# A quantised feed-forward inside a four-block chain: bias, Gelu, passes and down product arranged otherwise, and the norm's Exp behind its own Ln

## The chip, the cores and the metric

One Trainium2 chip, 8 cores on two dies. Each core runs the same program on the whole batch, rolled so that its own sequence comes first, and writes its own sequence at the end. The metric is the device time of one execution in microseconds, that of the slowest core; lower is better.

## The reference

`x` has 8 sequences of 256 tokens of 128 features. Eight gated branches are added to it one after the other: an attention with bias, a mixture of experts, an alignment by dynamic time warping, a feed-forward with quantised weights and activations (the subject here), an attention, a second quantised feed-forward, an attention, and a stack of six local layers. Each branch reads a layer norm of `x`:

```python
def _layernorm(x, axis=-1, eps=1e-05):
    m = jnp.mean(x, axis=axis, keepdims=True)
    v = jnp.var(x, axis=axis, keepdims=True)
    return (x - m) / jnp.sqrt(v + eps)
```

The branch that changes is the fourth, 128 features to 512 and back:

```python
    def rmsnorm(x):
        return x * jax.lax.rsqrt(jnp.mean(x * x, axis=-1, keepdims=True) + EPS)
    def act_quant(x):
        scale = 127.0 / jnp.clip(jnp.max(jnp.abs(x), axis=-1, keepdims=True), 1e-05)
        q = jnp.clip(jnp.round(x * scale), -128.0, 127.0) / scale
        return x + jax.lax.stop_gradient(q - x)
    def weight_quant(w):
        scale = 1.0 / jnp.clip(jnp.mean(jnp.abs(w)), 1e-05)
        q = jnp.clip(jnp.round(w * scale), -1.0, 1.0) / scale
        return w + jax.lax.stop_gradient(q - w)
    def bitlinear(x, w, b):
        return jnp.einsum('bsd,fd->bsf', act_quant(rmsnorm(x)), weight_quant(w)) + b
    h = bitlinear(x, w1, b1)
    h = jax.nn.gelu(h, approximate=False)
    return bitlinear(h, w2, b2)
...
x = x + jnp.tanh(g_ffn[1]) * _L1_ffn_ref(_layernorm(x, axis=-1), ...)
```

## The kernel before

The program is written by hand for five engines: TensorE (PE), VectorE (DVE), ScalarE (ACT), GpSimd (POOL) and the DMA queue (SP). Each engine has a list of instructions in program order, and semaphores hold them together (`wait_ge`, `then_inc`). Nothing is scheduled by a tool: what stands first in an engine's list runs first, and an instruction that waits holds back all behind it.

`x` lies in SBUF with features in partitions, 2048 columns for the tokens, in four chunks (`NC`) of 512 (`CH`). A chunk has four tiles (`NT`) of 128 tokens, 16 tiles in all.

The layer norm is `ln_pe`, `ln_act`, `ln_dve` (lines 243 to 283). For each chunk PE multiplies by a centring matrix (L248), ACT squares (L258), PE averages (L251), ACT takes Ln (L261) and Exp with scale -0.5 (L264), and DVE multiplies (L269). ACT's list is skewed: in step c it has the Square of chunk c, the Ln of chunk c-1 and the Exp of chunk c-2. Eight norms have four chunks; the later ones have one.

The feed-forward is `f1_pe`, `f1_act`, `f1_dve` (lines 1198 to 1402). It has these stages.

Statistics: PE turns the four normed chunks so that tokens are in partitions (L1203), ACT copies and squares them (L1270, L1272), DVE takes the largest magnitude and the sum of squares of each token (L1335, L1338), ACT the root by Ln and Exp (L1274, L1276), DVE the scales, 16 columns wide (`quant_scale`, L1343 to L1348): `scale`, `deq`.

Quantising: for all four chunks ahead of anything else DVE multiplies each tile by its token factors (L1354), adds and subtracts a large constant that rounds (L1357), and clips to bf16 (L1358). PE turns them back (L1213), ACT copies (L1280).

Up loop, 16 tiles: PE makes a tile of 128 tokens by 512 hidden values in one of four PSUM banks (L1222), DVE multiplies by `deq` and adds the bias row, out of PSUM into `big` (L1362), ACT takes Gelu in place (L1288) and, a tile later, the Square with a sum (L1293), DVE the largest magnitude (L1366). PE may write a bank again once DVE has emptied it (`f1_h`). A table load (L1295), the last Square, Ln, Exp and the scales again follow.

Down part, four chunks: DVE quantises a chunk of four tiles in three passes (four of L1375, L1378 over 2048 columns, L1379), PE turns 16 blocks (L1238), ACT copies 2048 columns of bf16 (L1309), PE multiplies with tokens in partitions, four tiles by four slices (L1248), DVE dequantises and adds the bias in four pieces (L1387), PE turns the result back to features in partitions (L1257), DVE adds it to `x` with the gate (L1393). DVE's list in step c has the quantising of chunk c, the dequantising of c-1 and the residual of c-2.

POOL has nothing to do between the alignment before and L2490, an addition of a column to `x` after the following norm has read it. The next stage is the norm of the attention (L248 from 408.08 us on).

## Time and profile before

| | us |
|---|---|
| median of three executions | 863.86 |
| lowest, highest | 863.36, 898.42 |
| the profiled execution | 862.16 |
| span of the profiled execution, slowest core | 860.4 |
| spans of its eight cores | 854.9 to 860.4 |
| PE busy | 636.0 |
| DVE busy | 600.2 |
| ACT busy | 479.5 |
| POOL busy | 279.7 |

The span runs from the first to the last instruction; the time of the execution is 1.8 us longer. Busy times are of the slowest core, and the engines work side by side, so they don't add up to the span. All times of single instructions below are counted from the start of that span. The granted clock of PE has two levels here, shown as 0.50 (1.2 GHz) and 1.00 (2.4 GHz), with values between where a stretch has both.

### The profile page before, as it was taken

How to read it: one execution, taken by the hardware profiler on the slowest of the kernel's cores; microseconds unless marked ns; L12 is line 12 of the kernel's file. 1: busy time of each engine (PE TensorE's matmuls, PEld its weight loads, DVE VectorE, ACT ScalarE, POOL GpSimd, SP SyncE). 2: the span in 40 equal slices, each digit the busy share in tenths (PEclk: the TensorE clock that was granted, in tenths of full speed). 3: DMA queues.
4: the chain of work that ended last, by engine and by line, in shares of the span. 5: the costliest groups of instructions: out<-in, count | busy, mean ns of one | idle time of the engine just before them, and what ended most of it. 6: DMA issues, size and time to landing. Idle time of an engine off the chain costs nothing.

```text
span 860.4 us, 13383 instructions; the slowest of 8 cores (854.9 to 860.4 us)
## 1 busy us (share of the span) xinstructions
PE 636.0 (74%) x4846; PEld 393.9 (46%) x4846; DVE 600.2 (70%) x1268; ACT 479.5 (56%) x829; POOL 279.7 (33%) x243
## 2 busy tenths in 40 slices
PE   5698898959950026416889753579999999999995
PEld 2455343434320023116355321257777777777774
DVE  2786464964258886987457459378888888888883
ACT  3377646601360015653679355147777787777774
POOL 0465000571220000000556113155555554555550
PEclk9799999979985559555879877599999999999997
DMA  7296000000100000000000120121321404141010
GB/s 197 90 275 194 1 0 1 0 0 1 49 14 27 16 3 1 0 0 1 1 1 2 37 87 0 45 98 35 106 88 45 145 21 161 32 162 32 21 34 22
DMA packets 13280, 43.99 MB, mean 51 GB/s; under 512 B 3888, under 2 KB 5280, under 8 KB 10912
## 3 DMA queue, kind: packets, MB, share of 16 engines
q1 hardware_dynamic: 11088, 31.63, 12.2%
q10 hardware_dynamic: 2128, 11.52, 3.9%
q8 instruction: 39, 0.64, 0.3%
q14 instruction: 25, 0.20, 0.1%
HBM read 33.12 MB, written 0.13 MB: 39 GB/s over the span
## 4 chain that ended last, share of the span: by engine, by line
PE 56%; DVE 23%; ACT 12%; issue 5%; DMA 2%; POOL 1%; ACTq 0%; DVEq 0%; SPq 0%
PE ps L1712 5%; PE ps L248 4%; PE ps L357 3%; PE ps L1776 3%; PE ps L1811 3%; PE ps L1748 3%; PE ps L364 3%; PE ps L1836 2%; PE ps L251 2%; PE ps L1859 2%; PE ps L1816 2%; PE ps L1756 2%; PE ps L1804 2%; DVE big L1043 2%; PE ps L680 2%
## 5 line engine op out<-in xcount | busy, mean ns | idle before, releaser
L469 POOL TENSOR_TENSOR scratch<-scratch,small 128x1024 f32<-128x1024 f32 x32 | 60.8, 1902 | 45.7 <-DVE small L524 45.7
L2138 POOL TENSOR_TENSOR scratch<-big 128x512 f32<-128x512 f32 x24 | 35.9, 1498 | 102.0 <-issue 92.7
L2490 POOL TENSOR_SCALAR x<-x,small 128x512 f32<-128x512 f32 x4 | 6.2, 1563 | 169.0 <-PE ps L248 169.0
L269 DVE TENSOR_TENSOR xn<-ps,scratch 128x512 f32<-128x512 f32 (+1 forms) x33 | 22.1, 681 | 53.0 <-ACT scratch L264 52.9
L258 ACT ACTIVATE scratch<-ps 128x512 f32<-128x512 f32 (+1 forms) x34 | 19.8, 582 | 66.7 <-PE ps L248 66.7
L1712 PE MATMUL ps<-big 128*128 128x128 f32 x384 | 51.3, 284 | 2.3 <-ACT big L1954 2.2
L1712 PEld LDWEIGHTS ps<-big 128*128 128x128 f32 x384 | 47.9, 197 | 10.3 <-issue 9.0
L524 DVE TENSOR_REDUCE small<-scratch 128x16 f32<-128x1024 f32 x32 | 39.0, 1219 | 15.9 <-ACT scratch L447 15.2
L357 PE MATMUL ps<-constants,scratch 128*128 128x128 f32 x256 | 39.3, 302 | 11.9 <-ACT scratch L418 10.2
L248 PE MATMUL ps<-x,constants 128*128 128x512 f32 (+1 forms) x52 | 33.0, 738 | 16.6 <-DMA constants<-constants_d 10.5
L2158 POOL TENSOR_TENSOR big<-scratch 128x512 f32<-128x512 f32 x24 | 37.0, 1542 | 24.7 <-DVE scratch L2242 24.7
L413 ACT ACTIVATE big<-ps 128x1024 f32<-128x1024 f32 x32 | 32.8, 1025 | 21.8 <-PE ps L357 21.7
L357 PEld LDWEIGHTS ps<-constants,scratch 128*128 128x128 f32 x256 | 30.9, 154 | 26.2 <-ACT scratch L418 22.6
L1748 PE MATMUL ps<-big 64*64 64x96 f32 x768 | 42.1, 249 | 0.0
L418 ACT ACTIVATE scratch<-scratch 128x1024 f32<-128x1024 f32 x32 | 33.6, 1049 | 9.4 <-POOL scratch L469 9.4
L1748 PEld LDWEIGHTS ps<-big 64*64 64x64 f32 x768 | 33.1, 132 | 11.3 <-issue 11.3
L251 PE MATMUL ps<-scratch,constants 128*128 128x512 f32 (+1 forms) x68 | 36.9, 626 | 1.5 <-ACT scratch L258 0.9
L721 POOL TENSOR_TENSOR big<-big 128x512 f32<-128x512 f32 x8 | 10.5, 1310 | 79.4 <-ACT big L709 79.4
L2151 POOL TENSOR_TENSOR scratch<-scratch 128x512 f32<-128x512 f32 x24 | 34.6, 1442 | 1.9
L909 PE MATMUL ps<-small,constants 64*32 64x1 f32 x4 | 0.4, 193 | 44.8 <-DVE small L1060 44.8
L715 ACT ACTIVATE scratch<-ps 128x512 f32<-128x512 f32 (+1 forms) x10 | 6.0, 596 | 45.7 <-PE ps L639 42.8
L347 PE MATMUL ps<-scratch,big 32*128 32x256 f32 x256 | 25.7, 473 | 6.9 <-DVE scratch L519 4.5
(385 smaller groups left out, 1909.2 us busy)
## 6 DMA issues: line engine op xcount, KB each, us to landing
big<-local_attn ACTq DMA_DIRECT2D x4, 2050.0 KB, 7.8
big<-fside SPq DMA_DIRECT2D x8, 1024.0 KB, 8.1
xn<-y SPq DMA_DIRECT2D x24, 192.0 KB, 2.6
big<-local_attn SPq DMA_DIRECT2D x2, 2050.0 KB, 8.3
big<-y SPq DMA_DIRECT2D x24, 128.0 KB, 2.5
weights<-weights_d SPq DMA_DIRECT2D x1, 2164.0 KB, 14.4
big<-local_ffn ACTq DMA_DIRECT2D x4, 537.5 KB, 4.4
constants<-constants_d SPq DMA_DIRECT2D x1, 1356.5 KB, 13.7
```

The costliest lines, as they stand in the source:

```text
L248: nc.tensor.matmul(bank(c)[:, 0:w], C("centre"), part(src, c, w), start=True, stop=True).then_inc(sem("ln_centred"), 1)
L251: nc.tensor.matmul(bank(n + c - 1)[:, 0:w], C("mean"), part(sc2, c - 1, w), start=True, stop=True)\
L357: ins = nc.tensor.transpose(bank(TURN_BANK + a // 4)[:, a % 4 * P:(a % 4 + 1) * P], prob[j % 3][:, a * P:(a + 1) * P], ident)
L413: nc.scalar.activation(probT[b % 2][:, :, t, :], bank(TURN_BANK, 2).rearrange("p (a q) -> p a q", a=H // 2), ACT.Copy)\
L418: nc.scalar.activation(prob[j % 3], prob[j % 3], ACT.Exp).then_inc(sem("at_exp"), 1)
L469: nc.gpsimd.tensor_tensor(by_head(prob[j % 3]), by_head(prob[j % 3]), per_head(mx[j % 2]), ALU.subtract)\
L524: nc.vector.tensor_reduce(mx[j % 2].rearrange("p (r h) -> p r h", r=4), by_head(prob[j % 3]), AX.X, ALU.max)\
L1712: ins = nc.tensor.matmul(out[:, h * BT:(h + 1) * BT], LA(l, name)[:, at:at + P], xs[l % 2][:, WIN + blk * BT:WIN + (blk + 1) * BT], start= ...
L1748: ins = nc.tensor.matmul(bank(5)[rows, g * GK:(g + 1) * GK], q_rot[k % 2][rows, at:at + GQ], k_rot[rows, quad * PH + b * 2 + g // BG, firs ...
L2138: nc.gpsimd.tensor_tensor(by_pair(uq), by_pair(q_sw), shared_table(1, blk), ALU.mult).then_inc(sem("lo_uq"), 1)
L2151: nc.gpsimd.tensor_tensor(tk, tk, uk, ALU.add).then_inc(sem("lo_ka"), 1)
L2158: nc.gpsimd.tensor_tensor(q_rot[k % 2], tq, rq, ALU.mult).then_inc(sem("lo_qbd1"), 1)
```

## The change

1. `ln_act`: the Exp of a chunk follows the Ln of the same chunk; there are n+1 steps instead of n+2.
2. Bias by a product: POOL makes a diagonal matrix per token tile that holds `back` (the scale over the mean weight) in `spread_out`, and PE multiplies it with the bias rows in f32 into the bank, ahead of the bf16 product. Gelu then reads PSUM itself with `deq` as its scale; DVE's dequantising pass of the up loop is gone, and PE may write a bank again after Gelu (`f1_g`).
3. Squares of seven of 16 tiles (`ON_DVE`) go from ACT to DVE, as a product with a sum.
4. Quantising: root and scale are one factor (`rs`), the rounding constant is added in the same pass, the lower clip is gone and the upper one is one pass with the subtraction: two passes instead of three. Chunks 2 and 3 are quantised inside the up loop, behind the maxima of tiles 0 and 2. In the down part the fourth tile's pass is made by ACT (`scaled`).
5. Down product by channels: the weights are the stationary side, 512 tokens move; the result has features in partitions, in two banks in turn, and nothing is turned back. The token factors `deq2` come as rows: POOL makes diagonals, PE multiplies a matrix of ones with them (`scales`), ACT copies the bank, DVE multiplies (`residual`). ACT copies the turned blocks in two halves, and the product waits for each half by itself.
6. The down bias, times the gate, is added to `x` by POOL after the norm has read `x`.

The core of the diff:

```diff
@@ ln_act
-            for c in range(n + 2):
+            for c in range(n + 1):
...
-                if c > 1:
-                    act.wait_ge(sem("ln_log"), base + c - 1)
-                    nc.scalar.activation(part(sc2, c - 2, w), part(sc2, c - 2, w), ACT.Exp, scale=-0.5).then_inc(sem("ln_rstd"), 1)
+                    act.wait_ge(sem("ln_log"), base + c)
+                    nc.scalar.activation(part(sc2, c - 1, w), part(sc2, c - 1, w), ACT.Exp, scale=-0.5).then_inc(sem("ln_rstd"), 1)
@@ f1_pe, up
+                    if t == 0:
+                        pe.wait_ge(*need("f1_diag", c + 1))
                     if c > 0:
-                        pe.wait_ge(sem("f1_h"), k - NT + 1)
-                    nc.tensor.matmul(bank(UP_BANKS[t]), part(q1t, k, P), w1q, start=True, stop=True).then_inc(sem("f1_up"), 1)
+                        pe.wait_ge(sem("f1_g"), k - NT + 1)
+                    nc.tensor.matmul(bank(UP_BANKS[t]), spread_out[:, k, :], W("f1_b1"), start=True, stop=False)
+                    nc.tensor.matmul(bank(UP_BANKS[t]), part(q1t, k, P), w1q, start=False, stop=True).then_inc(sem("f1_up"), 1)
@@ f1_pe, down
+            def scales(c):
+                pe.wait_ge(*need("f1_diag2", c + 1))
...
+                for t in range(NT):
+                    ins = nc.tensor.matmul(bank(2 + c % 2)[:, t * P:(t + 1) * P], C("ones"), spread_out[:, NT * c + t, :], start=True, stop=True)
+                ins.then_inc(sem("f1_yT"), 1)
...
+                for j in range(FJ):
+                    if j % 2 == 0:
+                        pe.wait_ge(sem("f1_q2T_saved"), 2 * c + 1 + j // 2)
+                    ins = nc.tensor.matmul(bank(6 + c % 2), w2q[:, j * P:(j + 1) * P], part(q2t[c % 2], j), start=(j == 0), stop=(j == FJ - 1))
...
+            hidden_back(0)
+            for c in range(NC):
+                scales(c)
+                if c + 1 < NC:
+                    hidden_back(c + 1)
+                down(c)
@@ f1_pool, new
+            def spread(c, values):
+                return nc.gpsimd.tensor_tensor(spread_out[:, NT * c:NT * c + NT, :], ident.unsqueeze(1).broadcast_to([P, NT, P]),
+                                               values[:, NT * c:NT * c + NT].unsqueeze(2).broadcast_to([P, NT, P]), ALU.mult)
+            pool.wait_ge(*need("f1_back", 1))
+            for c in range(NC):
+                spread(c, f1s["back"]).then_inc(sem("f1_diag"), 1)
+            for c in range(NC):
+                pool.wait_ge(sem("ln_centred"), 5 * NC + c + 1)
+                nc.gpsimd.tensor_scalar(part(x, c), part(x, c), gated_b2, None, ALU.add).then_inc(sem("f1_x"), 1)
+            pool.wait_ge(*need("f1_deqd", 1))
+            pool.wait_ge(sem("f1_up"), TILES)
+            for c in range(NC):
+                spread(c, f1s["deq2"]).then_inc(sem("f1_diag2"), 1)
@@ f1_act
+            for k in range(TILES):
+                act.wait_ge(sem("f1_up"), k + 1)
+                nc.scalar.activation(hg[:, k, :], bank(UP_BANKS[k % NT]), ACT.Gelu, scale=f1s["deq"][:, k:k + 1]).then_inc(sem("f1_g"), 1)
+                if k > 0 and k - 1 not in ON_DVE:
+                    square(k - 1)
...
+                for half in range(2):
+                    nc.scalar.activation(q2t[c % 2][:, half * 2 * CH:(half + 1) * 2 * CH], bank(first + half).bitcast(BF16), ACT.Copy)\
+                        .then_inc(sem("f1_q2T_saved"), 1)
...
+                nc.scalar.activation(yt[c % 2][:], bank(2 + c % 2), ACT.Copy).then_inc(sem("f1_rows"), 1)
@@ f1_dve
+            def quantise_tokens(c):
                 for k in range(NT * c, NT * c + NT):
...
+                    ins = nc.vector.tensor_scalar(part(xt, k, P), part(xt, k, P), f1s["rs"][:, k:k + 1], ROUND, ALU.mult, ALU.add)
                 step(ins)
...
+                nc.vector.tensor_scalar(part(q1, c), part(xt, c), ROUND + 127.0, ROUND, ALU.min, ALU.subtract).then_inc(sem("f1_q"), 1)
...
+            quantise_tokens(0)
+            quantise_tokens(1)
...
+                    nc.vector.scalar_tensor_tensor(big[:, W_TMP:W_TMP + CH], hg[:, k, :], 1.0, hg[:, k, :], ALU.mult, ALU.mult,
+                                                   accum_out=f1s["ms2"][:, k:k + 1]).then_inc(sem("f1_ms2d"), 1)
...
+                nc.vector.tensor_tensor(yt[c % 2][:], bank(6 + c % 2), yt[c % 2][:], ALU.mult).then_inc(sem("f1_y"), 1)
...
+                nc.vector.scalar_tensor_tensor(x[:, cols(c)], yt[c % 2][:], tg[:, 5:6], x[:, cols(c)], ALU.mult, ALU.add)\
+                    .then_inc(sem("x_f1"), 1)
```

ACT's list in the norm ahead of the feed-forward, before. L258 is the Square, L261 the Ln, L264 the Exp.

```order
L258 ACTIVATE scratch<-ps 128x512 x2
L261 ACTIVATE scratch<-ps,constants 128x512
L258 ACTIVATE scratch<-ps 128x512
L261 ACTIVATE scratch<-ps,constants 128x512
L264 ACTIVATE scratch<-scratch 128x512
L258 ACTIVATE scratch<-ps 128x512
L261 ACTIVATE scratch<-ps,constants 128x512
L264 ACTIVATE scratch<-scratch 128x512
L261 ACTIVATE scratch<-ps,constants 128x512
L264 ACTIVATE scratch<-scratch 128x512 x2
```

The same place with the change; L259 is the Square, L262 the Ln, L264 the Exp.

```order
L259 ACTIVATE scratch<-ps 128x512 x2
L262 ACTIVATE scratch<-ps,constants 128x512
L264 ACTIVATE scratch<-scratch 128x512
L259 ACTIVATE scratch<-ps 128x512
L262 ACTIVATE scratch<-ps,constants 128x512
L264 ACTIVATE scratch<-scratch 128x512
L259 ACTIVATE scratch<-ps 128x512
L262 ACTIVATE scratch<-ps,constants 128x512
L264 ACTIVATE scratch<-scratch 128x512
L262 ACTIVATE scratch<-ps,constants 128x512
L264 ACTIVATE scratch<-scratch 128x512
```

Each Exp has moved up to its Ln, ahead of the next chunk's Square.

POOL's list from the end of the alignment (L983) to the attention (L459), with the change. L1277 are the diagonals, L1285 the addition to `x`; before, L2490 (now L2535) followed L983 at once.

```order
L983 MEMSET big 128x3525
L1277 TENSOR_TENSOR scratch<-constants,small 128x512 x4
L1285 TENSOR_SCALAR x<-x,small 128x512 x4
L1277 TENSOR_TENSOR scratch<-constants,small 128x512 x4
L2535 TENSOR_SCALAR x<-x,small 128x512 x4
L459 TENSOR_TENSOR scratch<-centred,constants 128x256 x2
```

Twelve operations now stand in a list that was empty in this stage.

PE's list in the down part, before: L1238 turns the hidden values, L1248 is the product, L1257 turns the result back.

```order
L1238 MATMUL ps<-identity_bf,big 128x128 x16
L1248 MATMUL ps<-quantised,big 128x128 x16
L1238 MATMUL ps<-identity_bf,big 128x128 x16
L1248 MATMUL ps<-quantised,big 128x128 x16
L1257 MATMUL ps<-constants,rstd 128x128 x4
```

And with the change: L1245 turns the hidden values, L1255 makes the factor rows, L1264 is the product.

```order
L1245 MATMUL ps<-identity_bf,big 128x128 x16
L1255 MATMUL ps<-scratch,constants 128x128 x4
L1245 MATMUL ps<-identity_bf,big 128x128 x16
L1264 MATMUL ps<-big,quantised 128x512 x4
L1255 MATMUL ps<-scratch,constants 128x128 x4
```

The turning of the next chunk now stands ahead of the product of a chunk, and the product has four instructions instead of 16.

## Rows read from the trace of the kernel before

**Rows 1.** The page: the chain that ended last, by engine.
```profile
PE 56%; DVE 23%; ACT 12%; issue 5%; DMA 2%; POOL 1%; ACTq 0%; DVEq 0%; SPq 0%
```
**Rows 2.** Windows: length, busy PE, PEld, DVE, ACT, POOL, PE's clock, DMA share, GB/s.
```profile
328.13:345.67 17.54, 10.02 (x32) 4.55 (x32) 12.11 (x24) 12.07 (x22) 0.00 (x0) 0.88 0.00 0
345.67:353.47 7.80, 3.33 (x16) 1.68 (x16) 7.53 (x25) 2.48 (x3) 0.00 (x0) 0.50 0.00 1
353.47:373.81 20.34, 7.68 (x16) 1.69 (x16) 20.20 (x33) 19.34 (x49) 0.00 (x0) 0.50 0.00 0
377.99:408.29 30.30, 17.26 (x145) 15.44 (x146) 23.50 (x43) 8.79 (x5) 0.00 (x0) 0.56 0.00 1
```
**Rows 3.** Timeline of the norm ahead of it: start, length, engine, line, what.
```profile
331.60 0.69 ACT L261 ACTIVATE scratch<-ps,constants 128x512 f32<-128x512 f32 x1 [0.26 <-PE ps L251]
...
333.90 0.62 ACT L264 ACTIVATE scratch<-scratch 128x512 f32<-128x512 f32 x1
...
336.81 1.14 ACT L264 ACTIVATE scratch<-scratch 128x512 f32<-128x512 f32 x2
```
**Rows 4.** Timeline: a norm that feeds the next, and after the last.
```profile
138.54 0.54 DVE L282 TENSOR_SCALAR xn<-xn,weights 128x512 f32<-128x512 f32 x1
...
139.92 3.87 PE L248 MATMUL ps<-x,constants 128*128 128x512 f32 x4 [2.07 <-DVE x L2522]
...
505.25 0.37 PE L1446 MATMUL ps<-constants,small 128*1 128x128 f32 x1 [4.97 <-DVE small L1548]
```
**Rows 5.** Timeline: scales of the tokens and the quantising of the first two chunks.
```profile
344.19 0.18 DVE L1343 TENSOR_TENSOR small<-small 128x16 f32<-128x16 f32 x1 [0.69 <-ACT small L1276]
...
345.67 1.12 DVE L1354 TENSOR_SCALAR big<-big,small 128x128 f32<-128x128 f32 x4
...
347.28 0.43 DVE L1358 TENSOR_SCALAR big<-big 128x512 bf16<-128x512 f32 x1
```
**Rows 6.** Timeline, POOL and DVE at once; POOL alone; POOL adding to x.
```profile
516.83 1.39 POOL L1507 TENSOR_TENSOR big<-y,scratch 88x512 f32<-88x512 f32 x1 [1.23 <-ACT y L1501]
517.13 1.37 DVE L1512 TENSOR_SCALAR scratch<-scratch 128x512 f32<-128x512 f32 x1
...
235.35 1.04 POOL L980 TENSOR_TENSOR y<-ctx_tokens 128x512 f32<-128x512 f32 x1
...
410.18 6.19 POOL L2490 TENSOR_SCALAR x<-x,small 128x512 f32<-128x512 f32 x4 [169.03 <-PE ps L248]
```
**Rows 7.** A group by line, 329 to 412 us: count, busy, mean ns, idle.
```profile
L1366 DVE TENSOR_REDUCE small<-big 128x1 f32<-128x512 f32 x16 | 10.8, 677 | 0.1
```
**Rows 8.** Timeline of PE: bf16 products at 1.2 GHz, f32 products at 2.4 GHz.
```profile
350.11 1.91 PE L1222 MATMUL ps<-quantised,big 128*128 128x512 bf16 x4
...
332.26 1.02 PE L251 MATMUL ps<-scratch,constants 128*128 128x512 f32 x2
...
333.12 1.02 PE L248 MATMUL ps<-x,constants 128*128 128x512 f32 x2
```
**Rows 9.** Windows: PE goes on without a break, and the clock rises.
```profile
408.00:410.00 2.00, 2.00 (x5) 0.97 (x4) 1.26 (x4) 0.00 (x0) 0.00 (x0) 0.54 0.00 0
410.00:412.00 2.00, 2.00 (x5) 0.70 (x5) 1.53 (x1) 1.35 (x3) 1.82 (x2) 1.00 0.00 0
```
**Rows 10.** One line of DVE with two SBUF operands: durations min/median/max.
```profile
L2522 DVE SCALAR_TENSOR_TENSOR x<-xn,tanh_gates,x x4: 750/750/752, 139.1 to 144.0; 128x512 f32<-128x512 f32 x4
```
**Rows 11.** Timeline of the down product: one chunk, and the end of the stage.
```profile
377.99 1.92 DVE L1375 TENSOR_SCALAR big<-big,small 128x512 f32<-128x512 f32 x4
...
381.20 1.23 DVE L1379 TENSOR_SCALAR big<-big 128x2048 bf16<-128x2048 f32 x1
...
382.48 1.89 PE L1238 MATMUL ps<-identity_bf,big 128*128 128x128 bf16 x16 [14.30 <-DVE big L1379]
384.40 1.88 ACT L1309 ACTIVATE big<-ps 128x2048 bf16<-128x2048 bf16 x1 [7.99 <-PE ps L1238]
...
408.08 2.77 PE L248 MATMUL ps<-x,constants 128*128 128x512 f32 x4
```

More of the change, by code:

```diff
@@ L1182, in build @@
         yt = [rstd, lnv]
+        spread_out = sc1[:].rearrange("p (t f) -> p t f", t=TILES)
+        ON_DVE = 3, 5, 7, 9, 11, 13, 15
         UP_BANKS = 2, 3, 6, 7
-        Q2T_BANKS = 0, 6
+        Q2T_BANKS = 0, 4
         f1s = {n: small[:, 16 * i:16 * i + TILES] for i, n in enumerate(
             ("ms", "mx", "r", "ln", "mr", "rec", "scale", "deq", "ms2", "mx2", "r2", "ln2", "mr2", "rec2", "scale2", "deq2"))}
+        f1s["rs"], f1s["rs2"], f1s["back"] = (small[:, 768 + 16 * i:768 + 16 * i + TILES] for i in range(3))
+        gated_b2, round_col = small[:, 820:821], small[:, 821:822]
         f1w = {n: small[:, 300 + 2 * i:301 + 2 * i] for i, n in enumerate(("abs1", "abs2", "mean1", "mean2", "inv1", "inv2"))}
@@ L1295, in f1_act, with square @@
-            act.preload_act_table_set(LN_EXP)
-            act.wait_ge(sem("f1_g"), TILES)
-            act.wait_ge(sem("f1_ms2"), TILES - 4)
-            nc.scalar.activation(part(sc2, (TILES - 1) % 4), hg[:, TILES - 1, :], ACT.Square,
-                                 accum_out=f1s["ms2"][:, TILES - 1:TILES]).then_inc(sem("f1_ms2"), 1)
-            act.wait_ge(sem("f1_ms2"), TILES)
+            def square(k):
+                done = k - sum(j < k for j in ON_DVE)
+                act.wait_ge(sem("f1_g"), k + 1)
+                if done > 3:
+                    act.wait_ge(sem("f1_ms2"), done - 3)
+                nc.scalar.activation(part(sc2, done % 4), hg[:, k, :], ACT.Square, accum_out=f1s["ms2"][:, k:k + 1])\
+                    .then_inc(sem("f1_ms2"), 1)
@@ new lines, in f1_act @@
+            act.preload_act_table(ACT.Gelu)
+            save_tokens(0)
+            save_tokens(1)
+            for k in range(TILES):
[3 more added lines that the diff above has]
+                    square(k - 1)
+                if k in (3, 7):
+                    save_tokens(k // NT + 2)
+            act.preload_act_table_set(LN_EXP)
@@ L1350, in f1_dve @@
+            nc.vector.tensor_scalar(gated_b2, W("f1_b2"), tg[:, 5:6], None, ALU.mult)
             dve.wait_ge(sem("f1_r"), 1)
             quant_scale("")
-            for c in range(NC):
+            nc.vector.tensor_scalar(f1s["back"], f1s["scale"], f1w["inv1"], None, ALU.mult).then_inc(sem("f1_back"), 1)
+            step(nc.vector.reciprocal(f1s["deq"], f1s["scale"]))
+            step(nc.vector.tensor_scalar(f1s["deq"], f1s["deq"], f1w["mean1"], None, ALU.mult))
+            def quantise_tokens(c):
@@ L1382, in dequantise @@
                 dve.wait_ge(sem("f1_down"), c + 1)
[L1383 to L1393 removed]
+                dve.wait_ge(*need("f1_rows", c + 1))
@@ L2599 @@
     put("f1_b1", rows(a["L1_ffn_b1"]))
-    put("f1_b2", rows(a["L1_ffn_b2"]))
+    put("f1_b2", col(a["L1_ffn_b2"]))
     for s, src, o in (("a2", "L2_xattn_", "bp"), ("a3", "L3_xattn_", "bo")):
```

127 lines of the change are left out of this document (51 added, 76 removed).

## The prediction

> **What bounds the kernel now.** I read the page's chain first: PE carries 56% of it, DVE 23%, ACT 12% [rows 1]. The change sits in one of eight stages, so shares of the whole say little; next came windows over that stage [rows 2], from its norm (328.13) to the next norm's first product (408.29), 80.2 us. There PE is not the bound. While the tokens are quantised DVE is busy 7.53 of 7.80 us. In the up loop DVE is busy 20.20 and ACT 19.34 of 20.34 us and PE only 7.68, at half clock. In the down part DVE works 23.50, PE 17.26 and ACT 8.79 of 30.30 us: a chain that goes from engine to engine. POOL does nothing in any of these windows. The timelines [rows 3 to 6, 11] then give the single steps. The sum is made against the profiled execution, 862.16 us, whose span is 860.4; the median of the three runs, 863.86, lies 1.7 above it, and I carry that over.
>
> **Norm roots follow logs.** ACT now issues Exp right behind its own Ln. Today chunk 0 has its Ln at 331.60 and its Exp at 333.90, behind a Square and the next Ln [rows 3]. Behind its Ln (0.69) it starts at 332.31, 1.6 us earlier. The last Exp gains little: today two Exps stand at the end, 1.14 us together; with one moved ahead, it saves 0.52, but the third and fourth Squares and the last Ln behind them come 0.15 to 0.3 later. I take 0.24 to 0.34 for a reader of the last chunk. The norm's length therefore falls only where a reader starts on chunk 0 and runs on. That is so in two places. The norm with affine and residual (DVE from 138.54) feeds the next norm chunk by chunk: PE waited 2.07 us and had fallen to half clock, its four pieces taking 3.87 us [rows 4]; 1.6 us go, and about half a microsecond of slow clock. Before the second quantised stage DVE alternates products and maxima up to 505.25 [rows 4]: 1.3. The others: 0.3, 0.24 and 0.3 saved, and about 0.15 and 0.1 lost where PE runs through and the last Square is late. Sum outside this stage: 2.1 + 1.3 + 0.84 - 0.25 = 4.0 saved. Inside, 0.34 more.
>
> **Quantising the tokens.** DVE loses the middle pass: per chunk four small passes (1.12) and one large (0.43) stay, 1.55 instead of 1.98 [rows 5], and only chunks 0 and 1 come ahead of the up loop. Ahead of them stand two extra operations of 16 columns (rs, back), 0.2 each. Alone, DVE would hand over chunk 1 at 345.67 - 0.34 + 0.4 + 3.1 = 348.8, and PE would begin the up loop at 349.3, where DVE began today's at 353.47 [rows 2].
> But POOL wakes on "back" at about 345.2 with four diagonal spreads and four additions to x, and POOL and DVE take turns. The rows: with POOL's L1507 running from 516.83 to 518.22, a DVE pass of SBUF data that needs 0.43 (the same shape, L1358) started at 517.13 and took 1.37, ending 0.28 after POOL [rows 5, 6]. A spread is bounded by 1.04 (L980) and 1.39 (L1507); I take 1.15. An addition to x is 1.56 (6.19 for four, less the tail, L2490). With turns of about 0.1 between, POOL is done 4 x 1.15 + 4 x 1.56 + 0.8 = 11.6 after 345.2, at 356.8, and DVE gets one pass per POOL operation. It has eleven to do before the hand-over, so eight stall: chunk 1 is ready at 357.7, PE begins at 358.3. No row shows an addition to x against a DVE pass (at 410.18 DVE had no such pass): it costs between 0 (then the hand-over is at 352.5, rival 2) and its full 1.56; I take the full, by the only POOL rows that meet DVE.
> The Trainium skill says the same of every POOL access: GPSIMD Engine Reference, section 8, has it share its SBUF interfaces with VectorE, in contention with DVE instructions in a 2-port mode or with two SBUF inputs. No run here yet shows it for a one-input operation.
>
> **The up loop.** PE now does two products per tile. The f32 one is two pieces, 0.86 us at 2.4 GHz (332.26 to 333.12) and 1.71 at 1.2; the bf16 one 0.43 at 1.2 (1.91 less its 0.2 tail, over four) and 0.22 at 2.4 [rows 8]. So 1.08 or 2.14 a tile. DVE has 16 maxima of 0.60 (0.68 with overlap), seven squares of 0.75 [rows 7, 10] and two quantisings: 9.6 + 5.3 + 3.1 = 18.0. ACT: 16 Gelus at 0.52 and nine squares at 0.61, 13.8, against 19.34 today. PE becomes the bound: 17.3, two rows of transposes 0.6, and a slow start. With PE idle before, the clock stands at 1.2 GHz. In the next norm PE was busy 2.00 of 2.00 us in two windows that follow each other, and the clock went from 0.54 in the one to 1.00 in the other [rows 9]. I put the first 3.5 us of the loop at half speed, so 1.75 are lost: 19.65. PE ends at 377.9; Gelu, last maximum, last square (0.2 + 0.65 + 0.6 + 0.83): 380.2; table load hidden behind the square; Ln, Exp, hand-over 0.7: 380.85. Scales take 1.5 as now: quantising of the hidden values starts at 382.4 instead of 377.99, 4.4 late.
> For DVE's squares the Vector Engine (DVE) Microarchitecture Reference of the Trainium skill, section 7, warns that this form with two SBUF sources that aren't bf16 runs at half throughput. The trace disagrees for the same form without accumulator: L2522 reads two f32 SBUF operands at 0.75 [rows 10], full rate. By the page the seven squares would cost 3.7 more; the sum stays with the row, and the rule is rival 5.
>
> **The down part.** Today quantising chunk 0 takes 4 x 0.48, 1.23 and 1.23, 4.4 us; PE transposes for 1.89, ACT copies for 1.88, PE multiplies for 1.9 [rows 11]. After: three passes and one of 1.23 on DVE, 2.7, the fourth pass on ACT; ACT's copy in halves (1.03 each), so the product starts a half earlier; dequantising is one product of 512 columns (0.69) instead of four pieces, and the four transposes back are gone from PE; four f32 products for the factor rows come in (1.71 at 1.2 GHz). But POOL's four spreads start with the first pass and stall four DVE passes: chunk 0 is ready at 387.6 (5.2 instead of 2.7 after the start), chunk 1 at 391.1. From there DVE and PE alternate, since the program places each chunk's product behind the next chunk's transposes and DVE's residual behind the next quantising: 2.7 + (transposes and product: 1.9 at 2.4 GHz, 3.6 at 1.2) + 1.4, 6.0 to 7.7 us a turn, two turns and a last product. At mixed clock (this stretch now shows 0.56 [rows 2]) PE ends at 410.0, all fast 406.5, all slow 413.5. Today the next norm starts at 408.29: 1.7 late.
>
> **Waits that are added.** DVE's large pass waits for ACT's fourth pass, which starts with the first of DVE's and takes 0.65: over before DVE is there. PE's f32 products wait for POOL: in the up loop only the first spread counts, done by 346.5, before chunk 0 is quantised; in the down part it is done at 383.8 and PE comes to it at 389.4, with the next chunk's transposes queued behind. The residual waits for the factor rows that ACT copied, which PE makes ahead of the product, and for x, shifted by 357. None of these ends last.
>
> **Sum.** 862.16 + 1.7 - 4.0 = 859.9, plus 1.7 to the median: 861.6. Its own range 857 to 867. A difference under 2% (17.3 us) is about what a measurement of this kernel can't tell from none.
>
> **Rivals.**
> 1. Slower: the clock never rises in the up loop, since DVE and ACT break PE's work into pieces as now (half clock for the whole 20 us [rows 2]). Then 16 x 2.14 + 1.2 = 35.4 instead of 19.65, 15.8 more: 877.4. It decides if PE is still at 1.2 GHz after the fourth tile. Against: at 2.14 a tile PE never waits for Gelu, and such f32 work raised the clock [rows 9].
> 2. The additions to x don't stall DVE. Hand-over 5.2 earlier, all else behind it too: 856.4.
> 3. Little contention: POOL slips between DVE's passes. Hand-over at 348.8 saves 8.9 against my sum; in the down part chunks 0 and 1 come 2.5 and 3.3 earlier, of which PE's slow first turn leaves some 1.5: 851.2. For it: DVE's small passes last 0.28, POOL has to catch a gap. Against: [rows 6]. With the down part all at 2.4 GHz, 847; under 846.6 only with a further gain.
> 4. The norms give nothing, because the reader of the last chunk sets each of them: 861.6 + 4.0 = 865.6. For it: 0.24 is all that the last Exp gains. Against: [rows 4].
> 5. The squares at half rate: DVE needs 18.0 + 3.7 = 21.7, over PE's 19.65, 2.0 more: 863.6.
>
> **How the numbers follow.** Forecast 0.46, rival 1 0.08, rival 2 0.16, rival 3 0.16, rival 4 0.09, rival 5 0.05. From 848 to 869 the range holds all but rival 1 and the tails of 3. Faster by over 2% needs rival 3 with fast clock and more: 0.07. Slower by over 2% (over 881) needs rival 1 together with 4 and a slow down part: 0.03. Within 2%: 0.90.
>
> **What would show it.** In the new profile: the DVE passes ahead of the up loop have durations of 1 to 1.6 us under POOL's (right), or all stay near 0.3 (rival 3); granted clock 1.00 in most of the up loop, 17 to 20 us long, tiles 1.08 apart; ACT and DVE with idle time in it, ended by PE; the down part 24 to 31 us; the stage, norm to norm, near 81.9 us against 80.2. Exp 0.7 behind its Ln in all norms. The forecast is wrong if the stage is under 76 us or over 86, or if the other norms give under 2 us.

## The result, and the profile after

The changed kernel takes 0.9857 of the time before, with a 95% interval of 0.9833 to 0.9881: some 12.3 us less than 863.86, or 851.5. The profiled execution took 851.93 us with a span of 850.1. The forecast was 861.6. Some executions of either kernel are longer because TensorE's clock is cut on a die or a pair of cores (a granted clock of 0.81 through the mixture of experts makes it 97 us instead of 88); the comparison leaves the longest out, and the tables below take the median of eight cores.

The chain that ended last in the kernel after, by engine, from the page (answers to [rows 1]):

```profile
PE 57%; DVE 23%; ACT 12%; issue 5%; POOL 1%; DMA 1%; ACTq 0%; DVEq 0%; SPq 0%
```

It says as little as before. Stage by stage the gain is plain. A stage is counted from the first centring product of its norm to that of the next.

| us, median of 8 cores | before | after |
|---|---|---|
| norm that feeds the next norm | 9.53 | 7.96 |
| mixture of experts | 90.57 | 88.24 |
| alignment | 98.19 | 97.62 |
| the quantised feed-forward | 79.45 | 73.94 |
| attention behind it | 80.63 | 82.00 |
| second quantised feed-forward | 48.44 | 46.73 |
| span | 858.0 | 848.4 |

Windows of the stage after, core 0 (columns as in [rows 2]): scales and quantising of two chunks; the up loop, to the end of the last Gelu; the down part.

```profile
342.83:350.69 7.86, 0.59 (x4) 0.35 (x4) 7.72 (x13) 0.74 (x2) 7.55 (x7) 0.50 0.00 1
351.16:371.25 20.09, 19.09 (x56) 8.39 (x56) 15.62 (x37) 16.46 (x36) 2.50 (x2) 0.93 0.00 0
375.38:400.06 24.68, 14.30 (x111) 11.96 (x113) 17.14 (x23) 12.73 (x16) 5.54 (x4) 0.74 0.00 1
```

In the norm ahead of it (timeline, answers to [rows 3]) each Exp now starts 0.72 behind its own Ln:

```profile
329.49 0.69 ACT L262 ACTIVATE scratch<-ps,constants 128x512 f32<-128x512 f32 x1 [0.26 <-PE ps L252]
330.21 0.63 ACT L264 ACTIVATE scratch<-scratch 128x512 f32<-128x512 f32 x1
```

and the norm that feeds the next (answers to [rows 4]) has PE's pieces two by two at full clock, after short waits, instead of 3.87 in one slow run after 2.07:

```profile
140.03 1.12 PE L249 MATMUL ps<-x,constants 128*128 128x512 f32 x2 [0.36 <-DVE x L2567]
...
141.87 1.12 PE L249 MATMUL ps<-x,constants 128*128 128x512 f32 x2 [0.72 <-DVE x L2567]
```

PE is busy 19.09 of 20.09 us in the up loop, where it was 7.68 of 20.34. The down part is 24.7 us instead of 30.3 on the core of [rows 2]; before, it was 28.6 to 30.1 over the eight cores, counted to the next norm. In the first window DVE is still busy nearly all the time. What it does there beside POOL, in the timeline (this answers to [rows 5]):

```profile
343.14 4.03 POOL L1277 TENSOR_TENSOR scratch<-constants,small 128x512 f32<-128x512 f32 x4 [104.38 <-DVE small L1395]
343.25 0.96 DVE L1397 TENSOR_SCALAR small<-small 128x16 f32<-128x16 f32 x1
344.25 3.67 DVE L1401 TENSOR_SCALAR big<-big,small 128x128 f32<-128x128 f32 x4
347.16 6.50 POOL L1285 TENSOR_SCALAR x<-x,small 128x512 f32<-128x512 f32 x4
347.95 0.43 DVE L1403 TENSOR_SCALAR big<-big 128x512 bf16<-128x512 f32 x1
348.30 1.51 DVE L1401 TENSOR_SCALAR big<-big,small 128x128 f32<-128x128 f32 x4
349.84 0.85 DVE L1403 TENSOR_SCALAR big<-big 128x512 bf16<-128x512 f32 x1
```

Here an operation of 16 columns takes 0.96 us, its like before it 0.23; the first four passes take 3.67. The operation of 16 columns and three of the passes (1.02, 1.08 and 1.08 us each) lie under the four diagonals (L1277), the fourth pass (0.74) already under the first addition to `x` (L1285). Under the additions the next four take 1.51. Without POOL beside it a single pass takes 0.28 (e4).

DVE in the up loop, groups by line (answers to [rows 7, 10]; the maxima wait 4.9 us in all for Gelu, the squares for nothing):

```profile
L1409 DVE TENSOR_REDUCE small<-big 128x1 f32<-128x512 f32 x16 | 10.8, 683 | 4.9 <-ACT big L1319 4.8
...
L1417 DVE SCALAR_TENSOR_TENSOR big<-big 128x512 f32<-128x512 f32 x7 | 4.8, 680 | 0.0
```

The timeline of the down part's first turn (answers to [rows 11]):

```profile
375.38 2.84 DVE L1428 TENSOR_SCALAR big<-big,small 128x512 f32<-128x512 f32 x3
375.56 5.54 POOL L1277 TENSOR_TENSOR scratch<-constants,small 128x512 f32<-128x512 f32 x4 [21.90 <-DVE small L1423]
378.25 1.95 DVE L1431 TENSOR_SCALAR big<-big 128x2048 bf16<-128x2048 f32 x1
380.12 2.05 DVE L1428 TENSOR_SCALAR big<-big,small 128x512 f32<-128x512 f32 x3
380.26 1.89 PE L1245 MATMUL ps<-identity_bf,big 128*128 128x128 bf16 x16 [9.73 <-DVE big L1431]
381.94 2.02 PE L1255 MATMUL ps<-scratch,constants 128*128 128x128 f32 x8
382.20 1.23 DVE L1431 TENSOR_SCALAR big<-big 128x2048 bf16<-128x2048 f32 x1
383.75 1.51 PE L1245 MATMUL ps<-identity_bf,big 128*128 128x128 bf16 x16
385.10 1.03 PE L1264 MATMUL ps<-big,quantised 128*128 128x512 bf16 x4
```

PE comes back from 9.73 us of waiting at half clock: 16 turnings take 1.89, later 1.07.

### The profile page after: what moved, and what is told of

Same layout as the page of the kernel before. It is cut to its first block, busy times and chain, and to the rows that moved or that the text cites. A ratio compares the mean times of both kernels' runs of the same rounds, so it can differ in the third digit from the quotient of the medians.

```text
span 850.1 us, 13375 instructions; the slowest of 8 cores (847.5 to 850.1 us)
## 1 busy us (share of the span) xinstructions
PE 645.2 (76%) x4843; PEld 399.1 (47%) x4846; DVE 588.2 (69%) x1247; ACT 482.1 (57%) x827; POOL 297.3 (35%) x255
## 4 chain that ended last, share of the span: by engine, by line
PE 57%; DVE 23%; ACT 12%; issue 5%; POOL 1%; DMA 1%; ACTq 0%; DVEq 0%; SPq 0%
PE ps L1756 5%; PE ps L357 4%; PE ps L1820 3%; PE ps L1855 3%; PE ps L364 3%; PE ps L1792 2%; PE ps L1880 2%; PE ps L1903 2%; PE ps L1848 2%; PE ps L1800 2%; PE ps L1860 2%; PE ps L249 2%; DVE big L1043 2%; PE ps L252 2%; PE ps L1228 2%
## 5 line engine op out<-in xcount | busy, mean ns | idle before, releaser
L1277 POOL TENSOR_TENSOR scratch<-constants,small 128x512 f32<-128x512 f32 x8 | 9.6, 1227 | 126.3 <-DVE small L1395 104.4
L259 ACT ACTIVATE scratch<-ps 128x512 f32<-128x512 f32 (+1 forms) x34 | 19.6, 577 | 58.4 <-PE ps L249 58.3
L2202 POOL TENSOR_TENSOR big<-scratch 128x512 f32<-128x512 f32 x24 | 37.0, 1542 | 24.7 <-DVE scratch L2286 24.7
L357 PEld LDWEIGHTS ps<-constants,scratch 128*128 128x128 f32 x256 | 31.7, 156 | 25.3 <-ACT scratch L418 21.1
L249 PE MATMUL ps<-x,constants 128*128 128x512 f32 (+1 forms) x52 | 31.2, 702 | 14.9 <-DMA constants<-constants_d 9.8
L347 PE MATMUL ps<-scratch,big 32*128 32x256 f32 x256 | 26.4, 485 | 6.7 <-DVE scratch L519 4.2
```

What stands on the lines that cost most here:

```text
L249: nc.tensor.matmul(bank(c)[:, 0:w], C("centre"), part(src, c, w), start=True, stop=True).then_inc(sem("ln_centred"), 1)
L357: ins = nc.tensor.transpose(bank(TURN_BANK + a // 4)[:, a % 4 * P:(a % 4 + 1) * P], prob[j % 3][:, a * P:(a + 1) * P], ident)
L2202: nc.gpsimd.tensor_tensor(q_rot[k % 2], tq, rq, ALU.mult).then_inc(sem("lo_qbd1"), 1)
```

## The experiments

Stage lengths of all runs, measured as above. "Both" is feed-forward plus attention. e4, e6, e7 and e9 were executed once each: they have no ratio with an interval, only the stages of the eight cores of that execution. In e11 the experts and the span are long because six of its eight cores had a granted clock near 0.81 in that stage.

| run | norm to norm | experts | feed-forward | attention | both | span |
|---|---|---|---|---|---|---|
| before | 9.53 | 90.57 | 79.45 | 80.63 | 160.1 | 858.0 |
| after | 7.96 | 88.24 | 73.94 | 82.00 | 155.9 | 848.4 |
| e1, norm alone | 7.96 | 88.26 | 78.09 | 80.47 | 158.6 | 852.0 |
| e2, old norm | 9.53 | 89.80 | 77.41 | 82.05 | 159.5 | 856.0 |
| e3, diagonals late | 7.97 | 88.31 | 70.57 | 81.98 | 152.6 | 845.2 |
| e4, additions late | 7.96 | 88.16 | 75.75 | 79.47 | 155.2 | 847.8 |
| e5, product first | 7.96 | 88.19 | 71.77 | 80.77 | 152.5 | 844.9 |
| e6, one-input diagonals | 7.96 | 88.17 | 72.49 | 79.48 | 152.0 | 844.2 |
| e7, no bias product | 7.96 | 88.27 | 72.49 | 79.55 | 152.0 | 844.4 |
| e9, factors late | 7.96 | 88.13 | 74.09 | 81.97 | 156.1 | 847.3 |
| e10, three edits | 7.96 | 88.24 | 67.42 | 81.91 | 149.3 | 842.1 |
| e11, fillers | 7.96 | 97.12 | 74.97 | 81.97 | 156.9 | 857.7 |
| e12, three edits, fillers | 7.97 | 88.01 | 63.80 | 82.08 | 145.9 | 837.4 |
| e13, three edits again | 7.97 | 88.09 | 67.46 | 81.95 | 149.4 | 841.0 |

### Which part gives what

The norm's edit alone, in the kernel before:

```diff
-            for c in range(n + 2):
+            for c in range(n + 1):
```

(with the Exp of chunk c-1 behind its Ln).

> The kernel before, with the norm's edit alone (Exp behind its own Ln). Theory: the norm edit gives 5 to 6 us outside the feed-forward: 1.6 in the norm that feeds the next, 0.9 to 2.3 in the stage behind it, 0.2, 0.6 and 1.7 in the others, as the stage lengths of the changed kernel show. Time near 858.5, ratio to before 0.994. Rival A, the forecast's sum: 4.3 us, 859.6, ratio 0.995. Rival B: the stages are shorter for another reason, such as the clock's phase, and the norm edit gives under 1 us: ratio 0.999 or more.

Measured: ratio 0.9976, interval 0.9922 to 1.003, which by itself excludes neither rival; in the profiled execution two cores had the clock of 0.81. The stages tell more: 1.6 saved from norm to norm, 2.3 in the experts, 0.5 in the alignment, 1.4 in the feed-forward, 1.25 in the second one; the median span falls by 6.0. Rival B's "under 1 us" falls, but its clock is in these numbers. In the feed-forward the hidden values' quantising starts 0.3 earlier (49.54 us after the stage's start instead of 49.84); the other 1.1 are in the down part, which takes 28.6 here on seven cores, and in the kernel before 28.6 on three cores and 29.6 to 30.1 on five. In the experts a core with the old norm took either 89.0 to 89.1 or 90.5 to 91.4 (before and e2), in the changed kernel 88.1 to 88.3. So 0.8 stand between the faster cores of the one and the other; as much again and more stands between cores that ran the same code.

> The changed kernel, with the old norm put back. Theory: what is left is the feed-forward's own gain, 12.4 less 5.5 = 6.9 us: 857.0, ratio 0.992. Its stage, norm to norm, stays near 74.3 us (now 74.0, before 79.5 in the median of the cores). Rival: the two parts help each other (the clock's phase), so that either alone gives under 4 us: ratio over 0.995.

Measured: ratio 0.9953, interval 0.9936 to 0.997. Its feed-forward takes 77.41, not 74.3: the stage alone gains 2.0, the norm's edit in it 1.4, both together 5.5. The missing 2.1 are clock. When PE starts the up loop, this run is 0.3 us behind the changed kernel (25.4 after the stage's start instead of 25.1), the loop adds 1.5 (20.8 in the median instead of 19.2) and the down part 1.7 (26.4 instead of 24.7). On core 0 the third tile's product, 4.4 us into the loop, was still slow here (1.40 us for its two f32 pieces, 1.02 at full clock); in the changed kernel the second was the last slow one (1.31), and tile three began at full clock 3.6 us into the loop.

The changed kernel shows the same by itself. Its core 1 had chunk 1 quantised at the same moment as the other seven (24.67), and its stage took 77.2 us instead of 74.0. Its up loop and down part (on core 0 19.4 and 24.7):

```profile
347.73:368.54 20.81, 20.81 (x59) 8.80 (x56) 15.21 (x37) 15.94 (x34) 2.51 (x2) 0.86 0.00 0
373.41:399.80 26.39, 15.24 (x112) 12.57 (x113) 17.15 (x23) 12.88 (x17) 5.54 (x4) 0.74 0.00 1
```

There too the third tile was slow (1.71), and in the down part the turning of the last chunk, 1.89 instead of 1.07. Same program, same hand-over, 3.2 us more: which of PE's bursts meet half clock decides it. So the rival holds in kind: the gains are not additive.

### POOL and DVE

> The changed kernel, in which POOL makes the diagonals of chunks 1 to 3, and the additions to x behind them, only once DVE has quantised chunks 0 and 1. Theory: the two-input spreads are what stretches DVE's eight small passes ahead of the up loop (5.2 us instead of 2.2). With three of the four gone, the passes of chunk 1 take 0.28 each, chunk 1 is ready 2 to 2.5 us earlier and the whole is 2 to 2.5 us shorter than the changed kernel: ratio to before near 0.983. Rival: the additions to x, now beside the maxima and the quantising in the up loop, stall DVE there, and the gain is given back: ratio near 0.986.

```diff
             for c in range(NC):
+                if c == 1:
+                    pool.wait_ge(sem("f1_q"), 2)
                 spread(c, f1s["back"]).then_inc(sem("f1_diag"), 1)
```

Measured: ratio 0.9866, interval 0.9809 to 0.9922; the stage 3.4 us shorter on six cores, the other two 72.9 and 73.4 with an attention of 79.5 to 79.6. The ratio is the rival's, but because two cores had 0.81 in the experts: of the 3.9 us by which chunk 1 is ready earlier, 3.4 are left at the start of the hidden values' quantising, so the additions beside the up loop take back 0.5 at most. Timeline of e3:

```profile
338.81 1.04 POOL L1277 TENSOR_TENSOR scratch<-constants,small 128x512 f32<-128x512 f32 x1 [104.30 <-DVE small L1397]
338.92 0.96 DVE L1399 TENSOR_SCALAR small<-small 128x16 f32<-128x16 f32 x1
339.92 0.88 DVE L1403 TENSOR_SCALAR big<-big,small 128x128 f32<-128x128 f32 x4
```

Four passes take 0.88 once POOL is silent, 3.67 under it; the one diagonal left still stretches the operation beside it to 0.96.

> The changed kernel with POOL's additions to x held back until four tiles of the up loop are made. Theory: a one-input addition costs DVE's passes little: in the changed kernel the second chunk's four small passes and large pass take 1.51 and 0.85 under additions, against 1.12 and 0.43 alone, so 0.8 in all. The hand-over of chunk 1 comes 0.4 to 0.8 us earlier and the stage is 73.2 to 73.6 instead of 73.9. Rival, the forecast's rule (every POOL operation takes a turn of its own length): four more stalls of 1.56 would have stood in the changed kernel, 5 us.

```diff
                 pool.wait_ge(sem("ln_centred"), 5 * NC + c + 1)
+                pool.wait_ge(sem("f1_up"), 4)
```

Measured: chunk 1 is quantised 6.33 us after `back` (L1395) starts, instead of 7.86: 1.5 earlier, twice the most that I expected and under a third of the rival's 5. The stage got longer all the same, 75.75, and the attention shorter, 79.47; both together 0.7 less. The earlier hand-over gained next to nothing in the sum: the down part takes 27.4 instead of 24.7 on the five cores that have the short attention, and 25.9 on the three that have the long one.

> The changed kernel with each diagonal made by four one-input multiplications of 128 columns (identity times a column of factors) instead of one two-input operation of 512. Same values. Theory: what stalls DVE is the two-input form. The first chunk's four small passes, which take 3.67 us beside the spreads, fall to 1.2 to 1.6, though POOL's own work grows to some 1.8 us a chunk; in the down part the first three passes of 512 columns (2.84) fall to 1.3 to 1.7. The stage is 2 to 3.5 us shorter than 73.9. Rival: POOL stalls DVE by being busy, whatever its form: the passes stay at 3 us and more, and the stage at 74 or longer, since POOL works longer.

```diff
-                return nc.gpsimd.tensor_tensor(...)
+                for k in range(NT * c, NT * c + NT):
+                    ins = nc.gpsimd.tensor_scalar(spread_out[:, k, :], ident, values[:, k:k + 1], None, ALU.mult)
```

Timeline of e6, the same place and then the down part:

```profile
338.34 9.44 POOL L1278 TENSOR_SCALAR scratch<-constants,small 128x128 f32<-128x128 f32 x15 [103.93 <-DVE small L1396]
338.42 0.31 DVE L1398 TENSOR_SCALAR small<-small 128x16 f32<-128x16 f32 x1
338.76 0.99 DVE L1402 TENSOR_SCALAR big<-big,small 128x128 f32<-128x128 f32 x4
...
366.49 1.30 DVE L1429 TENSOR_SCALAR big<-big,small 128x512 f32<-128x512 f32 x3
366.67 13.37 POOL L1278 TENSOR_SCALAR scratch<-constants,small 128x128 f32<-128x128 f32 x16 [11.35 <-DVE small L1424]
...
372.27 2.08 PE L1255 MATMUL ps<-scratch,constants 128*128 128x128 f32 x8 [1.27 <-POOL scratch L1278]
```

POOL works more than twice as long, and DVE's four passes take 0.99 instead of 3.67, its three 1.30 instead of 2.84. So the rival, any busy POOL, falls. The edit changes the width as well as the inputs, 128 columns for 512; but the additions, with one input and 512 columns, stretch passes of 0.28 to at most 0.74 and don't hold them for their own 1.6, while a two-input operation did so in [rows 6] too. So it is the two inputs that stop DVE; a wide operation with one input still costs it something.

The Trainium skill (SBUF — State Buffer, section "Who interferes with whom") has a DVE pass in a mode that uses both port pairs, as `tensor_scalar` can, and a POOL operation block each other for the whole of an instruction. With two-input operations on POOL the trace agrees (0.96 for 0.23, beside one of 1.04). With one-input operations it doesn't: in e6 four passes took 0.99 (0.88 alone), and one of 0.43 took 0.43 beside POOL. There the measurement decides. By the same section reductions stay out of it; the trace agrees: 0.69 for a maximum beside an addition, 0.68 elsewhere.

The stage gained less than I expected, 1.45 us instead of 2 to 3.5. The hidden values' quantising starts 3.9 earlier, but the down part takes 27.1 instead of 24.7: PE waits 1.27 for POOL's slower diagonals, its whole first turn runs at half clock, and so do the last turning and product (1.89 and 1.91 for 1.07 and 1.03). The attention is 2.5 shorter.

### The up loop

> The changed kernel without the f32 bias product in the up loop: the bias is left out of the hidden values, all else stays. Theory: PE bounds the up loop (1.08 us a tile, 0.86 of them the bias product), and DVE is next: 16 maxima at 0.63, seven squares at 0.68 and two quantisings, 18 us. The loop falls from 20 to 17.5 to 18.5 us, no more, and PE's granted clock, with PE at 2 of 5 us, falls to 0.50, as in the loop before. The stage is near 72. Rival: DVE or ACT bounds the loop already: no change in its length.

```diff
-                    nc.tensor.matmul(bank(UP_BANKS[t]), spread_out[:, k, :], W("f1_b1"), start=True, stop=False)
-                    nc.tensor.matmul(bank(UP_BANKS[t]), part(q1t, k, P), w1q, start=False, stop=True).then_inc(sem("f1_up"), 1)
+                    nc.tensor.matmul(bank(UP_BANKS[t]), part(q1t, k, P), w1q, start=True, stop=True).then_inc(sem("f1_up"), 1)
```

Windows of e7, up loop (to the last square) and down part:

```profile
347.84:365.76 17.92, 9.16 (x26) 2.50 (x24) 16.40 (x40) 17.60 (x38) 2.51 (x2) 0.50 0.00 0
368.07:395.21 27.14, 16.00 (x112) 13.21 (x113) 17.14 (x23) 13.08 (x17) 5.54 (x4) 0.70 0.00 1
```

Counted the same way the changed kernel's loop takes 21.4 (351.16 to 372.56). So PE bounds it by 3.5 us; without the product ACT is the busiest, 17.60 of 17.92. The granted clock stays at 0.50, and the down part pays: 27.1 instead of 24.7. Of 4.0 us gained at the start of the hidden values' quantising 1.5 are left in the stage. The attention is 2.5 shorter.

### The down part

> The changed kernel with another order of PE's list in the down part: the down product of chunk 1 stands ahead of the turning of chunk 2, and so on, instead of behind it. Theory: a turn of the down part (now 6.4 and 6.0 us) is a chain DVE quantising 2.5, PE turning 1.0, PE product 1.2, DVE residual 1.4, only because the product of the chunk before stands behind the turning of the next. With the product ahead, DVE goes from quantising to residual without a wait: a turn of 3.9 us. Against it the last chunk shows its ACT copies, 1 to 2 us. The down part takes 20 to 21 us instead of 24.7, ratio to before near 0.981. Rival: PE idles in the turns, falls to 1.2 GHz and gives most of it back, or the copies on ACT bound the turn: under 1.5 us, ratio 0.984 or more.

```diff
-            hidden_back(0)
             for c in range(NC):
+                if c != 1:
+                    hidden_back(c)
                 scales(c)
-                if c + 1 < NC:
-                    hidden_back(c + 1)
+                if c == 0:
+                    hidden_back(1)
                 down(c)
```

Measured: ratio 0.9857, interval 0.979 to 0.9924, too wide to tell 0.981 from 0.984; the down part 22.7 us instead of 24.7, short of the 20 to 21 expected. Timeline of e5, two quantisings behind one another:

```profile
388.23 1.27 DVE L1429 TENSOR_SCALAR big<-big,small 128x512 f32<-128x512 f32 x3
...
392.07 1.27 DVE L1429 TENSOR_SCALAR big<-big,small 128x512 f32<-128x512 f32 x3
...
393.11 1.91 PE L1264 MATMUL ps<-big,quantised 128*128 128x512 bf16 x4
```

This turn, from chunk 2 to chunk 3, is 3.84 us, as expected (3.9), instead of 6.4. But it is the only one that the new order shortens: chunk 2 is ready 14.7 us after the start as before, chunk 3 2.5 earlier. And the down part is only 2.0 shorter, since the end gives back the rest: ACT's copies of the last chunk show, and PE ran its third product at half clock (1.91 for 1.03) after 2.25 us of waiting.

> The changed kernel, in which POOL makes the diagonal of the down factors of chunk c only when DVE has quantised chunk c (for c over 0). Theory: three of the four spreads leave the quantising of chunks 0 and 1. Its passes (2.84 + 1.95 and 2.05 + 1.23) fall by 2.4 to 3 us together, chunk 1 is ready 2 to 3 us earlier; PE's first turn, at half clock (1.9 + 2.0), hides part: stage 72 to 73 instead of 73.9. Rival: the turn is PE's, at slow clock, and nothing is gained: 73.9.

```diff
+                if c > 0:
+                    pool.wait_ge(sem("f1_q2"), c + 1)
                 spread(c, f1s["deq2"]).then_inc(sem("f1_diag2"), 1)
```

Chunk 1 is ready 5.8 us after the start instead of 8.05, as the theory has it, and nothing comes of it, as the rival has it: down part 24.8. PE's first turn runs wholly at half clock (1.89, 2.02, 1.91), but that is only half of it: chunk 3 is still ready 1.3 earlier than in the changed kernel (19.8 instead of 21.1), and the last turn loses the rest. Its turning, in the timeline of e9, and its product (1.65) met half clock, where the changed kernel had 1.07 and 1.03:

```profile
393.69 1.89 PE L1245 MATMUL ps<-identity_bf,big 128*128 128x128 bf16 x16 [3.13 <-DVE big L1433]
```

> The changed kernel with three edits together: the diagonals of chunks 1 to 3 after the quantising of chunk 1, the down product ahead of the next turning, and the factor diagonals each behind its chunk's quantising. Theory: the first brings the scales of the hidden values 3.5 us earlier, as it did alone; the second takes 2.0 from the down part, and the third, which alone gained nothing because PE's own slow turn was next, adds up to 1 now that the product doesn't wait for the turning. Stage 68 to 69.5 us instead of 73.9; with the attention behind it 149 to 151 instead of 155.9; ratio to before near 0.978. Rival: PE, with more idle time between its pieces, stays at 1.2 GHz in the down part and gives back half: stage and attention together over 151.5, ratio near 0.982.

Measured: 67.4, lower than expected, the down part 21.5; both stages 149.3. The ratio, 0.9828 (0.9652 to 1.0004), can't tell forecast and rival apart, as some cores had a lower granted clock in both kernels on this chip; e13 is the same kernel on another.

### The clock by itself

> The changed kernel with PE kept busy in its two long waits, by f32 products whose result nobody reads: 12 ahead of the first transpose back of tokens, 9 behind the last up product. Theory: what the stage gives back is PE's clock, which falls in these waits. With the clock still at 2.4 GHz when chunk 0 comes, the first two up tiles take 1.08 instead of 2.2 and 1.4 us and the transposes 0.4 instead of 0.6: 1.8 saved; in the down part the first turn (1.89 + 2.02 + 1.51) saves 0.5 to 1.5 more, as far as chunk 1 is ready. Stage 70.5 to 72 instead of 73.9. Rival A: the chip takes it back, the clock falls later in the stage or in the attention, and both together stay at 155.9. Rival B: the clock doesn't matter in the stage, DVE sets it: 73.9.

```diff
+            def fill(n):
+                for i in range(n):
+                    nc.tensor.matmul(bank(5), ident, W("f1_b1"), start=True, stop=True)
+            fill(12)
             tokens_back(0)
...
+            fill(9)
```

Windows of the up products, from the first one's start to the last one's end, in the changed kernel and in e11:

```profile
351.16:370.53 19.37, 19.09 (x56) 8.39 (x56) 15.13 (x37) 15.77 (x34) 2.50 (x2) 0.93 0.00 0
```

```profile
349.96:367.97 18.01, 17.90 (x55) 8.23 (x58) 14.95 (x37) 15.61 (x34) 0.83 (x1) 1.00 0.00 1
```

The loop takes 18.0 instead of 19.4 us: 1.4 are what the slow start costs. But the twelve fillers ended at 349.0, while chunk 0 was quantised at 345.5, and the gain was lost ahead of the loop, which began 1.7 later. The down part gained 0.3 on core 0 (24.4), with a granted clock of 0.83 to 0.88 and not 1.00, and was 26.2 on four other cores. So the stage stayed at 74.1 on core 0. The fillers were badly sized, so the total says nothing on either rival.

> The three edits together, and PE kept busy with fewer fillers, so that they end before the data come: 5 ahead of the first transpose of tokens, 8 behind the last up product. Theory: the up loop takes 17.9 us at full clock, as it did with 12 fillers, instead of 19.7, and the first turn of the down part (1.89 + 2.02 + 1.91) is halved, so that the first down product ends 2 us earlier. Stage 63.5 to 65 instead of 67.4. Rival: the clock comes back at fixed moments whatever PE did, or falls later in the stage or in the attention (over 82): stage and attention together stay within 1 us of the 149.3 of the three edits.

> The three edits together once more, the same kernel on the same chip as the run with fillers: stage 67.4 and attention 81.9 on every core, median of the spans near 842. Ratio to before 0.978 where no core is disturbed in the mixture of experts; with a pair of cores at granted clock 0.81 there, some 9 us more and 0.989.

Measured: e13 0.9801 (0.9769 to 0.9832), e12 0.976 (0.9728 to 0.9791); medians 844.65 and 841.01 on the same chip. Windows of e12, up loop and down part:

```profile
344.91:363.14 18.23, 17.87 (x58) 7.96 (x58) 16.09 (x37) 15.88 (x34) 9.41 (x7) 1.00 0.00 1
368.16:387.59 19.43, 14.39 (x115) 9.27 (x116) 15.23 (x23) 12.52 (x16) 4.33 (x4) 1.00 0.00 1
```

Granted clock 1.00 throughout. The stage is 63.8, 3.7 less than in e13 by products whose result nobody reads: 0.2 ahead of the loop, 1.3 in it, 2.2 in the down part. The attention takes nothing back (82.08 against 81.95). The rival falls: the clock is part of the price of this stage, and PE's waits make it. Both kernels are faster than the changed one, whose ratio was 0.9857 (0.9833 to 0.9881) on another chip; e12's whole interval lies under 0.98, e13's doesn't.

## Why the prediction missed its point and held its range

The range (848 to 869) held the time; the point lay 10 us too high, and outside its own range of 857 to 867. The time came out at rival 3 (851.2), but by luck and not by rival 3's steps: it has chunk 1 ready 20.7 us after the stage's start and passes near 0.3 under POOL; they took 1.0 to 1.1 under the diagonals, and chunk 1 was ready at 24.7, where rival 2 puts it (24.4).

| step, us after the stage's start | forecast | measured, core 0 |
|---|---|---|
| chunk 1 quantised | 29.6 | 24.7 |
| PE starts the up loop | 30.2 | 25.1 |
| up products, length | 19.65 | 19.4 |
| hidden values' quantising starts | 54.3 | 49.35 |
| from there to chunk 0, chunk 1 | 5.2, 8.7 | 4.8, 8.05 |
| from there to the next norm | 27.6 | 24.7 |
| stage | 81.9 | 74.0 |

- **Norms.** Forecast 4.0 outside the stage. Measured in the five stages of the table: 1.6 + 2.3 + 0.6 + 1.7, less 1.4 in the attention; with 0.2 and -0.6 from the two ends, 4.4. The sum fits partly by luck: the experts gained 2.3 against 0.3 and the attention lost 1.4, and in both the clock has a share (e1). Inside the stage the edit's own 0.3 is as forecast (0.34). Rival 4 is out.
- **Quantising the tokens: the step that failed.** "One DVE pass per POOL operation" held for the two-input diagonals (0.96, 1.02, 1.08 and 1.08, expected 1.15 and a gap of 0.1). For the additions I took the full 1.56 each, 5.2 in all, from rows of a two-input operation [rows 6]. They cost 1.5 (e4), 3.7 less. And POOL was done with a diagonal in 1.0, not 1.25 with the gap: 1.0 less over four. That is 4.7 of the 4.9. Rival 2 named this; I gave it 0.16, and the bound at zero was the nearer one.
- **Up loop.** PE-bound, 1.07 a tile, the clock up by 3.6 us into it: as forecast, on seven cores. The 3.5 that I put for it came from no row, and on core 1 the third tile was still slow. Rival 1 is out. ACT was dearer than I had it, a Gelu 0.69 instead of 0.52 and 0.19 more for each sum of squares, which cost nothing under PE's bound. The squares on DVE took 0.68 with accumulator, so rival 5 is out. The Trainium skill (Vector Engine (DVE) Microarchitecture Reference, section 7) has two SBUF sources that aren't bf16 halve the throughput of this form; here, with both operands the same tile, they didn't.
- **Down part: a term mis-sized.** Chunks 0 and 1 came as forecast within 0.7. The turns were 6.4 and 6.0, at the lower end of my 6.0 to 7.7, since the products and the later turnings met full clock (1.03 and 1.07; 0.74 over the part, where I went by the 0.56 of before). That is the other 2.9: 0.65 of it stand when chunk 1 is ready, the rest is the turns.
- **Stage and wrong-if.** 74.0 lies under the 76 that I named, so by my own sign the forecast was wrong. What I left out: the edits meet through the clock. Alone they give 1.4 and 2.0 in this stage (e1, e2), together 5.5. A small slip: today's next norm starts at 408.08, not at 408.29 as I read, so the forecast's stage was 1.9 longer than the one before, not 1.7.
- **The carry.** My sum for the profiled execution was 859.9; it took 851.93, 8.0 less, of which 7.9 are the stage. The 1.7 that I carried over to the median weren't there the second time.

What stays open: what decides which of PE's bursts meet half clock; why a pair of cores gets 0.81 in the experts in some executions, and whether the norm's edit makes that more frequent. The runs don't tell, since the kernel before was disturbed too on one chip.

## What to carry to other kernels

Before POOL is given work beside DVE, look at its form: two tensor inputs stopped DVE's SBUF-to-SBUF passes, one input at 128 columns hardly did, one at 512 stretched them; and let POOL wait until DVE's critical passes are over, even if POOL ends later. Where PE alternates between waiting and short bursts, price each burst at half clock as well as at full, and reckon that a step made earlier may be paid back in a later burst, as in e9; try products that nobody reads in the wait, few enough to end before the data come. Compare edits in pairs as well as alone, stage by stage and core by core: here 1.4 and 2.0 made 5.5.
